# Beta's sigmoid made once, a projection bank served between two transposed halves, and an output projection in two parts

### What does this kernel compute?

```python
xn = layernorm(x)                          # x: (8, 256, 256)
q, k, v = xn @ Wq, xn @ Wk, xn @ Wv        # 16 heads of 128
beta = sigmoid(betas)                      # (1, 16, 1, 128)
for each segment of 64 tokens:             # delta-rule memory, per sequence and head
    att_dot = softmax(mask(q @ k.T / sqrt(128))) @ v
    sq, sk  = elu(q) + 1, elu(k) + 1
    att_mem = sq @ mem / (sq @ z)
    delta   = v - sk @ mem / (sk @ z)
    mem, z  = mem + sk.T @ delta, z + sk.sum()
    out     = (beta * att_mem + (1 - beta) * att_dot) @ Wo
g = silu(ffn(xn))                          # 256 -> 688 -> 256, weights looked up in a table of 16
return x + out * g
```

### What was edited?

Beta: the kernel loads all 16x128 values once (into a free part of `att_mem`), takes the exponential on ACT and the sum and reciprocal on DVE ahead of the first step, writes the result to DRAM as `sigmoids`, and for each pair of heads the sync queue loads `beta` from there, broadcast to all partitions, once the last `vb` of the pair before is made. DVE still makes 1 - beta for each pair. The order of ACT at the end of a step: the keys of `fill(0, 2)` are read out between the two transposed halves `attT(0)` and `attT(1)`. The order of DVE: `sigma(.., 0)` moves from the start of the next step to between `attT_rest(0)` and `attT_rest(1)`; it waits there for `skn(0)` of the next step on PE, which reads the old `sig_k`. PE: the Wo product is in two parts of eight rows; what stood behind `update(0)` and behind `apply(3)` moves.

```diff
+    sigmoids = nc.dram_tensor("sigmoids", (H, DK), fp32, kind="Internal").ap()
...
+        beta_all = att_mem[0:H, 0, 1, :]
...
-                sp.dma_start(beta_raw[:, :], betas.rearrange("a h b v -> (a b) (h v)")
+            def load_beta(n):
+                sp.dma_start(beta[:, :], sigmoids.rearrange("(a h) v -> a (h v)", a=1)
                              [:, bass.ds(n * HW, HW)].to_broadcast((P, HW))).then_inc(beta_loaded, 16)
...
+            sp.wait_ge(beta_r_done, 1)
+            sp.dma_start(sigmoids[:, :], beta_all[:, :]).then_inc(sigmoids_out, 16)
+            sp.wait_ge(sigmoids_out, 16)
+            load_beta(0)
             sp.wait_ge(xnT_done, NB * NC)
...
             with sp.Fori(1, NHP) as n:
                 sp.wait_ge(w_lo_done, n * 3)
+                load_weights(n)
+                sp.wait_ge(vb_done, n * 2 * NB)
                 sp.wait_ge(beta_done, n)
-                load_weights(n)
+                load_beta(n)
...  ACT, step
                 if swap:
                     split_hi(hp + 1, V_)
-                    beta_exp(hp + 1)
                 if front:
                     softmax_exp(u + 1, 0)
                     attT(0)
-                    attT(1)
                     if front2:
                         fill_out(u + 2, 0, False)
+                    attT(1)
...  DVE, ahead of the steps, at t == 1
+                if t == 1:
+                    betas_sigmoid()
...
-            betas_sum(0)
-            for h in range(HU):
-                betas_inverse(0, h)
-            betas_copied(0, first=True)
             betas_ready(0)
...
+            sigma(1, 1, 0)
...  DVE, step
-                if front:
-                    sigma(w, 1 - par, 0)
                 other((0, 1))
                 mem_add(0)
...
-                if t == NB - 1 and not last:
-                    betas_copied(hp + 1)
...
-                betas = t == NB - 2 and not last
-                if betas:
-                    betas_sum(hp + 1)
                 for h in range(HU):
                     attT_rest(h)
-                    if betas:
-                        betas_inverse(hp + 1, h)
+                    if h == 0 and not (last and t >= NB - 2):
+                        sigma(w + 1, par, 0)
...  PE
-                for r in range(part * RUN // 4, (part + 1) * RUN // 4):
+                for r in range(part * RUN // 2, (part + 1) * RUN // 2):
...  PE, step
                 update(0)
-                wo_part(0)
                 pt(0)
...
                 if with_wo:
-                    wo_part(1)
+                    wo_part(0)
                 else:
                     score(0)
                 update(2)
                 pv(1, 0)
-                wo_part(2)
+                wo_part(1)
                 pv(1, 1)
                 apply(3)
-                wo_part(3)
                 fill(5)
```

More of the change, by code:

```diff
@@ L125, in build @@
         delta1 = sb("delta1", [P, HU, BPB, V1], fp32, attn)
-        beta_raw = sb("beta_raw", [P, HW], fp32, attn)
         beta = sb("beta", [P, HW], fp32, attn)
@@ L166, in build @@
         wo_hi_done, wo_lo_done = sem("wo_hi_done"), sem("wo_lo_done")
-        beta_c_done = sem("beta_c_done")
+        betas_in, sigmoids_out = sem("betas_in"), sem("sigmoids_out")
         beta_e_done, beta_d_done, beta_r_done, beta_done = (sem("beta_e_done"), sem("beta_d_done"),
@@ L259, in load_weights @@
                       .then_inc(w_loaded[i], 16)
-                sp.dma_start(beta_raw[:, :], betas.rearrange("a h b v -> (a b) (h v)")
+            def load_beta(n):
+                sp.dma_start(beta[:, :], sigmoids.rearrange("(a h) v -> a (h v)", a=1)
                              [:, bass.ds(n * HW, HW)].to_broadcast((P, HW))).then_inc(beta_loaded, 16)
             load_block(0)
+            sp.dma_start(beta_all[:, :], betas.rearrange("a h b v -> (a b h) v")).then_inc(betas_in, 16)
             load_weights(0)
@@ L408, in turn @@
                         if t == NB - 1:
-                            pool.wait_ge(beta_c_done, hp + 2)
+                            pool.wait_ge(beta_loaded, 16 * hp + 32)
                         first_values(w, par)
@@ L433, in _ @@
             pool.wait_ge(zeros_set, 8)
-            pool.wait_ge(beta_c_done, 1)
+            pool.wait_ge(beta_loaded, 16)
             first_values(0, 0, first=True)
@@ L472, in split_hi @@
                 copy(w_hi[:, i, :], w_raw[:, i, :]).then_inc(w_hi_done, 1)
-            def beta_exp(n):
-                act.wait_ge(beta_loaded, n * 16 + 16)
-                nc.scalar.activation(beta_raw[:, :], beta_raw[:, :], ACT.Exp, scale=-1.0).then_inc(beta_e_done, 1)
             for i in range(3):
@@ L489, in _ @@
             std(slice(TPB, NT))
+            act.wait_ge(betas_in, 16)
+            nc.scalar.activation(beta_all[:, :], beta_all[:, :], ACT.Exp, scale=-1.0).then_inc(beta_e_done, 1)
             def fill_out(w, i, first):
@@ L660, in _ @@
             softmax_exp(0, 0)
-            beta_exp(0)
             fill_out(1, 0, False)
@@ L716, in _, with betas_sigmoid @@
             nc.vector.memset(v1[:, :, :, :, DK:V1], 1.0).then_inc(attT_out, 2)
+            def betas_sigmoid():
+                dve.wait_ge(beta_e_done, 1)
+                nc.vector.tensor_scalar(beta_all[:, :], beta_all[:, :], 1.0, None, ALU.add).then_inc(beta_d_done, 1)
+                dve.wait_ge(beta_d_done, 1)
+                nc.vector.reciprocal(beta_all[:, :], beta_all[:, :]).then_inc(beta_r_done, 1)
             def moments(t):
@@ L752, in _ @@
             normalise(1)
[L754 to L772, removed]
             def betas_ready(n):
-                dve.wait_ge(beta_c_done, n + 1)
-                nc.vector.tensor_scalar(beta_1m[:, :], beta_raw[:, :], -1.0, 1.0, ALU.mult, ALU.add).then_inc(beta_done, 1)
+                dve.wait_ge(beta_loaded, n * 16 + 16)
+                nc.vector.tensor_scalar(beta_1m[:, :], beta[:, :], -1.0, 1.0, ALU.mult, ALU.add).then_inc(beta_done, 1)
                 dve.wait_ge(beta_done, n + 1)
@@ L1052, in wo @@
                     pe.wait_ge(wo_lo_done, RUN // 2)
-                for r in range(part * RUN // 4, (part + 1) * RUN // 4):
+                for r in range(part * RUN // 2, (part + 1) * RUN // 2):
                     done = mm3(out_[:, 0:D], attT_hi[:, r, :], attT_lo[:, r, :], wo_hi[:, r, :], wo_lo[:, r, :],
                                r == 0, r == RUN - 1)
-                if part == 3:
+                if part == 1:
                     done.then_inc(wo_done, 1)
@@ L1301, in _ @@
             pe.wait_ge(attT_out, 2 + 2 * NHP * NB)
-            for part in range(4):
+            for part in range(2):
                 wo(NHP * NP - 1, part, tr[0])
```

### What did one profiled run look like?

The page is one execution under the profiler, slowest core; times in us unless marked ns, Lnnn a source line. Parts: engine busy times, 40 slices in busy tenths (PEclk is TensorE's granted clock), DMA queues, the critical chain, the costliest instruction groups (busy, mean ns, idle before and its releaser), DMA issues.

```text
span 923.8 us, 19440 instructions
## 1 busy us (share of the span) xinstructions
PE 870.5 (94%) x6130; PEld 793.0 (86%) x6130; DVE 662.8 (72%) x1697; ACT 558.2 (60%) x1290; POOL 638.6 (69%) x463
## 2 busy tenths in 40 slices
PE   4989999999999999999999999999999999889997
PEld 3768989798979898889888888989898988789997
DVE  7887786878677876877687868786778787643323
ACT  4766666667566666766566656675666575633332
POOL 4399959767786777677968597668867799413223
PEclk9999999999999999999999999999999999999999
DMA  7400001000100010001000100001000000000112
GB/s 235 132 1 1 2 23 44 1 0 0 64 1 0 0 64 1 0 0 64 1 0 0 48 17 0 0 10 55 1 0 0 24 1 1 13 24 12 45 45 58
DMA packets 20698, 22.91 MB, mean 25 GB/s; under 512 B 1600, under 2 KB 18336, under 8 KB 20640
## 3 DMA queue, kind: packets, MB, share of 16 engines
q1 hardware_dynamic: 20640, 22.31, 7.8%
HBM read 15.75 MB, written 2.10 MB: 19 GB/s over the span
## 4 chain that ended last, share of the span: by engine, by line
PE 61%; DVE 15%; ACT 11%; issue 9%; POOL 3%; DVEq 0%; DMA 0%; ACTq 0%; POOLq 0%
PE cb L1164 7%; PE pj L998 7%; PE pj L1000 6%; PE pj L999 6%; PE cb L1176 4%; PE sx L999 4%; PE sx L998 4%; PE sx L1000 4%; PE sx L1045 4%; ACT k_raw L458 2%; ACT prob L527 2%; PE tr L1204 2%; DVE delta L854 2%; ACT r_x L517 2%; ACT attT_hi L458 2%
## 5 line engine op out<-in xcount | busy, mean ns | idle before, releaser
L362 POOL TENSOR_SCALAR hit<-idx_now,small 128x544 f32<-128x544 int32 x128 | 284.1, 2220 | 9.4
L367 POOL TENSOR_TENSOR w_acc<-w_acc,hit 128x544 f32<-128x544 f32 x128 | 175.8, 1373 | 13.5 <-POOL hit L362 0.5
L592 ACT ACTIVATE att_mem<-cb,small 64x128 f32<-64x128 f32 x256 | 92.9, 363 | 54.3 <-DVE delta L854 49.7
L998 PE MATMUL pj<-xT_hi,w_hi 128*128 128x512 f32 x256 | 113.1, 442 | 13.1 <-ACT r_x L517 11.3
L376 POOL TENSOR_TENSOR v_first<-v,beta 64x256 f32<-64x256 f32 x64 | 48.9, 765 | 84.3 <-ACT v L458 52.6
L1000 PE MATMUL pj<-xT_hi,w_lo 128*128 128x512 f32 x256 | 101.9, 398 | 0.0
L999 PE MATMUL pj<-xT_lo,w_hi 128*128 128x512 f32 x256 | 101.4, 396 | 0.0
L854 DVE SCALAR_TENSOR_TENSOR delta<-cb,small,vb 64x128 f32<-64x128 f32 x256 | 89.8, 351 | 11.8
L889 DVE TENSOR_TENSOR attT_lo<-tr,attT_hi 128x512 fp32r<-128x512 f32 x64 | 69.6, 1112 | 36.8 <-ACT attT_hi L458 36.8
L527 ACT ACTIVATE prob<-sx,small 128x128 f32<-128x128 f32 x256 | 75.3, 408 | 34.0 <-DVE small L805 34.0
L451 POOL TENSOR_TENSOR hT_lo<-h_f,hT_hi 128x512 fp32r<-128x512 f32 x24 | 32.4, 1353 | 85.2 <-ACT hT_hi L458 85.2
(11 more groups left out here) (146 smaller groups left out, 2585.2 us busy)
## 6 DMA issues: line engine op xcount, KB each, us to landing
idx_now<-looked SPq DMA_DIRECT2D x8, 272.0 KB, 2.4
looked<-w_acc SPq DMA_DIRECT2D x8, 272.0 KB, 2.4
xn<-in_L_attn_x SPq DMA_DIRECT2D x4, 512.0 KB, 8.5
w_raw<-in_L_attn_Wk SPq DMA_DIRECT2D x8, 256.0 KB, 3.2
w_raw<-in_L_attn_Wq SPq DMA_DIRECT2D x8, 256.0 KB, 3.4
w_raw<-in_L_attn_Wv SPq DMA_DIRECT2D x8, 256.0 KB, 3.8
xn<-in_L_attn_Wo SPq DMA_DIRECT2D x1, 2048.0 KB, 9.6
x_in<-in_L_attn_x SPq DMA_DIRECT2D x16, 128.0 KB, 2.6
```

Source lines behind the costliest of these rows:

```text
L362: nc.gpsimd.tensor_scalar(hit[:, k % 2, :], idx_now[:, :], float(k), lut_bc[:, k:k + 1], ALU.is_equal, ALU.mult).then_inc(hit_done, 1)
L367: nc.gpsimd.tensor_tensor(w_acc[:, :], w_acc[:, :], hit[:, k % 2, :], ALU.add).then_inc(acc_done, 1)
L592: done = nc.scalar.activation(att_mem[rows, h, seg - 1, :], cb[h][rows, b * V1:b * V1 + DK], ACT.Copy, scale=r_den[rows, h, b:b + 1])
L998: mm(out_, a_hi, b_hi, start=first, stop=False)
```

### How fast was the old version?

| | before |
|---|---|
| median of 3 runs | 926.67 us (926.41 to 926.91) |
| the profiled execution's own time | 925.57 us |
| its span in the profile | 923.8 us |
| granted TensorE clock, mean | 0.996 |
| PE busy | 870.5 us, 94% |
| DVE busy | 662.8 us, 72% |
| POOL busy | 638.6 us, 69% |
| ACT busy | 558.2 us, 60% |
| chain that ended last | PE 61%, DVE 15%, ACT 11%, issue 9%, POOL 3% |

### What happened to the run time?

New time over old: 0.9935, so faster.

| | before | after |
|---|---|---|
| median | 926.67 us | 920.71 us (5 runs, 920.44 to 922.02) |
| ratio | | 0.9935, 95% interval 0.9919 to 0.9952 |
| span of the profiled execution | 923.8 us | 918.9 us |
| granted TensorE clock, mean | 0.996 | 0.989 |

The change is faster by 6.0 us; 10.9 us was forecast, with a range of 909 to 923. The clock of the profiled execution after was a little lower, but another execution of the same kernel had 0.995 and took 920.47 us, so the clock does not carry the result.

The account below looks back on a forecast made before the run. TensorE, busy for 94% of the span and taking instructions in order, was held to bound the attention steps, so only its waits could be won. Sum: 926.7 - 14 + 4.5 - 1.4 = 915.8 us, between 909 and 923.

Parts of the forecast that it names:

- sign: Whole kernel: faster by over 0.2%, chance 0.88; within 0.2%, 0.05; slower, 0.07.
- The wait of `fill(2)`: TensorE's wait for ScalarE's relu of `fill(0)`'s keys goes: 31 x 0.45 = 14 us gained.
- VectorE loses its slack in the steps with Wo: Without `wo_part(0)` between `update(0)` and `apply(1)`, the first delta has no slack; `update(1)` waits: 15 x 0.3 = 4.5 us lost.
- The price of 0.3 us: Wait expected at `update(1)` in each of 15 Wo steps, taken from 6.1 us over 20 times in the profile before.
- Beta is off TensorE's path, but for 1.4 us at the start: Beta's work costs TensorE nothing, except that the first update waits 1.37 us for `v_first`: 1.4 us gained.
- Fewer Wo parts save nothing: Wo product on TensorE: the matmuls stay as many, so fewer parts gain nothing.
- The strongest way to slower: `attT_rest(1)` behind the waiting `sigma` delays `mem_add(0)`: 0.55 us in 31 steps, 0.6 in 15, about 938 us; slower: 0.07.

### Why was the prediction right in sign and in its main step, and its gain too large?

(In a step TensorE runs `skn`, `fill(2)`, `update(0)`, `apply(1)` and `update(1)` in this order. `apply(1)` reads the memory after VectorE's `mem_add(0)`; `update(1)` needs the first delta, which is made from what `apply(1)` gives. t is the block within a pair of heads, 0 to 3; the steps t = 0 and t = 2, but for the very first, have the Wo product. `sigma` is elu + 1 of keys or queries.)

The main cause of the 6.0 us: ScalarE reads the keys out of the projection bank `pj0` between the two transposed halves, so that TensorE finds it free for `fill(2)`. That wait fell from 11.3 us to 0.7 us of idle time, and by starts the gap ahead of `fill(2)` fell by 17.8 us over 31 steps. The same gap closes when the orders of ScalarE and VectorE alone are changed (921.1 us against 926.2 us), and stays when beta alone is changed.

- *The wait of `fill(2)`, 31 times 0.45 us, 14 us gained.* Right mechanism, sized low: 0.53 us in steps with Wo, 0.66 us in the others, 17.8 us in all.
- *VectorE loses its slack in the steps with Wo, and the wait comes at `update(1)`, 4.5 us given back.* This is the step that failed, in place and in size. `update(1)` did not wait in those steps (0.88 us from its start to the next group, as before). The wait came one link earlier, at `apply(1)`, which wants `mem_add(0)`: in the steps with Wo it was 0 before and is 5.0 us after. By starts those steps gave back 8.4 us. VectorE did stand idle 1.09 us ahead of the first delta before the change, but I took its instructions to last as long in their new place as in the old. The price of 0.3 us was also taken from the wrong steps: of the 6.1 us that TensorE waited for ScalarE's `att_mem` before, none was in a step with Wo, and 4.2 us were at `update(2)`.
- *All other steps, put at nothing but for beta's 1.4 us.* Besides `fill(2)`, the steps t = 1 gained 5.0 us, the steps t = 3 lost 3.3 us, and the start with steps 0, 29 and 30 lost 6.2 us. In all 12.9 us were given back, where the prediction had 4.5 us less 1.4 us. The range of 909 to 923 us held in part by luck: the gain was sized 3.8 us too low and the loss 9.8 us too low. With 14 us gained and 12.9 us given back the sum would have been 925.6 us, outside it.
- *What set that size: GpSimd.* A `sigma` that starts during GpSimd's 1.4 us addition of the looked-up weights takes up to 1.2 us longer. With the additions cut to one column the kernel before takes 908.9 us and the changed one 894.5 us. So the change is worth 14.4 us without the long additions, and some 8 us of that are lost to them. In the kernel before they cost 11.0 us in the seven steps t = 1, 4.8 us in t = 3 and nothing in the steps with Wo; in the changed kernel 3.7, 8.0 and 7.4 us. That GpSimd's additions cause the loss is shown. Two ways are seen. One is `sigma`: ahead of `mem_add(0)` in a step t = 2 it takes 1.58 us, and 0.41 us once the additions are short. The other is GpSimd's own queue: beyond the first update TensorE waits for its `v_first`, the first segment's values times beta, for 3.5 us after and 1.8 us before, mostly in the last pair of heads, and not at all with short additions. So about 1.7 us of the 8 are not a matter of `sigma`; the shares were not measured apart. Where the additions would fall was not forecast.
- *Beta is off TensorE's path, but for 1.4 us at the start.* For the kernel before with its old order the new beta alone gained nothing and took 930.3 us against 926.2 us; its trace shows longer `sigma`s in the steps t = 3. The first update's wait did go, but the first step started 1.1 us later and took 1.1 us longer, so the 1.4 us were not gained. Wrong for the new order: with `sigma` between the low parts, the old beta's two reciprocals hold back `mem_add(0)` in every fourth step, and beta made once saves 7.8 us over seven steps with short additions. I had judged each part of the change against the old schedule.
- *Fewer Wo parts save nothing.* Not contradicted: with four parts again the changed kernel took 918.5 us against 920.7 us, within the uncertainty of both.
- *The strongest way to slower, `attT_rest(1)` (the low part of the second transposed half) held behind a `sigma` that waits for `skn(0)`, 938 us.* The mechanism is real, and it is what left `mem_add(0)` no slack. VectorE stands idle 23.0 us in 31 steps for that transpose. But without long additions `apply(1)` follows without a wait in the steps t = 0, 2 and 3 of the changed kernel, so there it costs TensorE only where something else delays VectorE too. In the steps t = 1 `apply(1)` waits even with short additions, some 0.8 us in the changed kernel and 0.3 to 0.5 us in the one before, on every pass of the loop but the first; why stays open.

By the Trainium skill, "SBUF — State Buffer", section "Who interferes with whom", a VectorE instruction with two SBUF inputs contends with a GpSimd instruction that reads SBUF, and the later one waits. The additions agree: of 38 `sigma` instructions that started during one in the kernel before (between 60 and 760 us of its span), 37 were stretched, by up to 1.15 us, and ended 0.15 to 0.42 us behind the addition. In the changed kernel 27 of 44 were stretched; nine others started within 0.02 us of the addition's own start and kept their length, and there the addition took 1.61 to 1.75 us in place of 1.34. The other GpSimd instruction, `hit` (one tensor and a scalar, 2.1 us, reading SBUF too), does not hold `sigma` up like that: of 89 that started during one in the kernel before none was stretched, and in the changed kernel 3 of 85, by up to 0.44 us (with short additions 14 of 67, by up to 0.48 us). There the measurement decides. It is not free of contention either: a `hit` beside a `sigma` took up to 2.54 us.

### What carries over to other kernels?

When instructions of one engine are moved, ask not only what they wait for but what runs beside them: an elementwise instruction with both inputs in SBUF can last three times as long beside a two-input GpSimd instruction, and a link of a serial chain has no slack for it. To size a change of order in such a kernel, shorten the colliding instruction in both kernels and compare those; this also shortens its own engine's queue, so look for waits on that engine as well. And judge the parts of a change together: work that is free in the old order can lie on the path in the new one.

### What did the runs show of the hardware?

- A `sigma` of 0.42 us took 1.58 us, and one of 0.56 us took 1.72 us (with the new beta alone), when it started 0.03 to 0.06 us behind the start of a GpSimd addition of 1.3 to 1.4 us. GpSimd's other product with two inputs does it too: of 30 that started during a `v_first` in the kernel before 24 were stretched, by up to 0.55 us. Reads of PSUM were not touched: the 64 maxima over a PSUM bank in the kernel before took 0.69 us at most, many beside such an addition.
- The sum of the stretching was the same before and after, 26.9 and 27.6 us in `sigma` instructions that started during an addition. Only its place changed.
- The new order alone varied from 916.3 to 925.7 us over five runs at granted clocks of 0.992 to 0.998, the kernel before from 924.9 to 927.2 us over eight. The slowest had a clock of 0.993 and the fastest 0.996, so the clock does not explain it; a shifting phase of GpSimd against VectorE would, but it was seen in single traces only.
- The step that opens the loop body costs about 1 us more on each later pass than on the first: 20.36 us, then 21.33 to 21.49 us, in the changed kernel with short additions. VectorE answers `update(0)` there only 1.69 us after its start in the pass shown, as against 0.63 to 0.76 us in other steps:

```profile
344.53 0.76 DVE L834 TENSOR_TENSOR mem<-cb,z_first 128x258 f32<-128x258 f32 x2 [1.25 <-PE cb L1149]
```

It is the place where the loop on VectorE starts anew, and the wait of `apply(1)` in the steps t = 1 stands there in the kernel before as well (1.06 to 1.08 us from the start of the last instruction of `pt(0)` to `apply(1)` on the later passes, 0.11 us on the first; part of it is an addition's); what costs the time was not tried.
